# A two-layer graph network on one core: X1T of the first layer evicted in two halves

**Trace summary.** How to read it: one execution, slowest core, us unless ns; L and a number is a source line. 1 busy time by engine, 2 the same in 40 slices (tenths; PEclk the granted TensorE clock), 3 DMA queues, 4 the chain that set the end, 5 groups by cost and what they waited for, 6 DMA issues and landing times.

```text
span 1031.0 us, 16823 instructions
## 1 busy us (share of the span) xinstructions
PE 938.3 (91%) x4861; PEld 655.3 (64%) x4861; DVE 549.5 (53%) x1653; ACT 635.5 (62%) x1377; POOL 699.7 (68%) x743
## 2 busy tenths in 40 slices
PE   0599999999999999659999999999999999999997
PEld 0466666666666666436766766666666666666674
DVE  3799999999999999312222232232222322222322
ACT  0499999999999999714444444444444444444443
POOL 2777666666666667467777777777777777777710
PEclk9999999999999999959999999999999999999999
DMA  4569888888888887576877677777777776786762
GB/s 116 131 196 253 242 253 235 241 239 251 233 245 233 251 248 223 188 195 151 248 230 211 200 218 233 236 209 206 228 241 207 208 211 214 225 231 212 213 198 103
DMA packets 259740, 221.80 MB, mean 215 GB/s; under 512 B 66220, under 2 KB 229488, under 8 KB 259648
## 3 DMA queue, kind: packets, MB, share of 16 engines
q1 hardware_dynamic: 236464, 175.10, 57.9%
q0 software_dynamic: 22144, 45.40, 15.6%
q10 hardware_dynamic: 1040, 0.22, 0.1%
HBM read 143.56 MB, written 77.07 MB: 214 GB/s over the span
## 4 chain that ended last, share of the span: by engine, by line
PE 39%; POOL 35%; issue 12%; ACT 6%; DMA 4%; DVE 1%; POOLq 0%; ACTq 0%
POOL YG L457 20%; POOL YS L449 14%; PE ps L696 11%; PE ps L709 9%; ACT X1T L638 5%; PE pw L688 5%; PE ps L704 4%; DMA YG<-h_scratch,pair_windows 4%; PE ps L700 2%; PE ps L750 2%; PE pw L772 2%; PE ps L745 1%; POOL XG L440 1%; PE pw L788 1%; ACT H L613 1%
## 5 line engine op out<-in xcount | busy, mean ns | idle before, releaser
L440 POOL DMA_INDIRECT XG<-in_x_dram,pair_windows x245 | 244.3, 997 | 126.1 <-issue 73.4
L457 POOL DMA_INDIRECT YG<-h_scratch,pair_windows x245 | 247.4, 1010 | 87.5 <-issue 72.6
L449 POOL DMA_INDIRECT YS<-h_scratch,pair_windows x196 | 191.3, 976 | 62.2 <-issue 59.3
L582 DVE TENSOR_TENSOR XR<-ZR,XR 128x1024 f32<-128x1024 f32 x49 | 60.1, 1227 | 281.4 <-DMA XR<-x1t_scratch 248.7
L601 ACT ACTIVATE H<-XD,NMR,RX 128x128 f32<-128x128 f32 x392 | 163.9, 521 | 3.1 <-DVE NMR L508 3.1
L648 ACT ACTIVATE ZR<-ps,c_cols 128x1024 f32<-128x1024 f32 x49 | 54.5, 1113 | 166.6 <-PE ps L755 166.6
L613 ACT ACTIVATE H<-pw,NMR,RX 128x128 f32<-128x128 f32 x392 | 141.7, 473 | 1.1 <-DVE NMR L508 1.1
L696 PE MATMUL ps<-OH,HE 128*128 128x368 f32 (+1 forms) x392 | 126.0, 465 | 0.0
L750 PE MATMUL ps<-OH,M 128*128 128x368 f32 (+1 forms) x392 | 124.0, 459 | 0.0
L750 PEld LDWEIGHTS ps<-OH,M 128*128 128x128 f32 x392 | 74.5, 190 | 55.9 <-issue 23.4
L564 DVE TENSOR_SCALAR OHT<-DB,consts_sb 128x64 f32<-128x64 f32 x98 | 21.9, 272 | 155.7 <-DMA DB<-in_dst_dram 150.0
(11 more groups left out here) (94 smaller groups left out, 1571.8 us busy)
## 6 DMA issues: line engine op xcount, KB each, us to landing
XD<-in_x_dram SPq DMA_DIRECT2D x49, 512.0 KB, 4.3
x1t_scratch<-X1T SPq DMA_DIRECT2D x49, 512.0 KB
h_scratch<-H SPq DMA_DIRECT2D x49, 512.0 KB
YD<-h_scratch SPq DMA_DIRECT2D x49, 512.0 KB, 6.0
XR<-x1t_scratch SPq DMA_DIRECT2D x49, 512.0 KB
out_dram<-XR SPq DMA_DIRECT2D x49, 512.0 KB, 7.0
EA<-in_eaT_dram SPq DMA_DIRECT2D x98, 160.0 KB
XG<-in_x_dram,pair_windows POOLq DMA_INDIRECT x245
```

The costliest lines, as they stand in the source:

```text
L440: nc.gpsimd.indirect_dma_start(out=XG[:, t % G_SLOTS, c, :], out_offset=None, in_=x, in_offset=bass.IndirectOffsetOnAxis(ap=PW[:, t, c, 0: ...
L449: nc.gpsimd.indirect_dma_start(out=YS[:, t % D_SLOTS, c, :], out_offset=None, in_=h1_dram[0:min(t + 2, NB) * SUPER, :], in_offset=bass.Ind ...
L457: nc.gpsimd.indirect_dma_start(out=YG[:, t % E_SLOTS, c, :], out_offset=None, in_=h1_dram, in_offset=bass.IndirectOffsetOnAxis(ap=PW[:, t, ...
```

**Starting point.**

| what | value |
|---|---|
| median of 3 runs | 1035.79 us |
| profiled execution | 1033.14 us, span 1031.0 us |
| busy, share of the span | PE 91%, POOL 68%, ACT 62%, DVE 53% |
| first layer | from about 25 to 415 us of the span |
| L638 ACT, X1T whole, 128x1024, between 40 and 415 us | mean 1113 ns, x47, idle before 14.9 us in all |
| L623 ACT, left half of RT, 128x512, same stretch | mean 608 ns |
| L654 ACT, an eviction of 128x512 in the second layer | mean 687 ns, x49 |

**Reference program.**

```python
h = jnp.maximum(_layernorm(x, axis=-1), 0.0)
# layer 0: rst = (1 + eps) * h + segment_sum(h[src], dst);  x = x + rst @ W + b
x = x + _L0_gnn_ref(h, L0_gnn_W, L0_gnn_b, L0_gnn_eps, src, dst)
h = jnp.maximum(_layernorm(x, axis=-1), 0.0)
# layer 1: msg = relu([h[dst], h[src], edge_attr, u] @ W1.T + b1), summed per dst
#          x = x + relu([h, sum, u] @ W2.T + b2)
x = x + _L1_gnn_ref(h, edge_index, edge_attr_128, L1_gnn_u, batch0, ...)
```

**Change tried.** A semaphore z_left is added. TensorE signals the left half of z by it and the right half by z_made. ScalarE evicts each half on its own, each with a signal, so that x1t_ready counts two for a block. TensorE waits for the first count before the first four transposes of X1T and for the second before the last four. The store of X1T waits for both.

```diff
@@ fast_sync
-                        sp.wait_ge(x1t_ready, t + 1)
+                        sp.wait_ge(x1t_ready, 2 * t + 2)
@@ fast_scalar
                     if 0 <= i < NB:
-                        act.wait_ge(z_made, i + 1)
                         if i >= S_SLOTS:
                             act.wait_ge(x1t_stored[i % S_SLOTS], 16 * (i // S_SLOTS))
-                        nc.scalar.activation(X1T[:, i % S_SLOTS, :], ps[1][:, :], ACT.Identity,
-                                             bias=K[:, C_B0:C_B0 + 1]).then_inc(x1t_ready, 1)
+                        for half in range(2):
+                            act.wait_ge(z_made if half else z_left, i + 1)
+                            at = slice(half * HALF, (half + 1) * HALF)
+                            nc.scalar.activation(X1T[:, i % S_SLOTS, at], ps[1][:, at], ACT.Identity,
+                                                 bias=K[:, C_B0:C_B0 + 1]).then_inc(x1t_ready, 1)
@@ fast_tensor
-                        pe.wait_ge(x1t_ready, t + 1)
                         if t >= 2:
                             pe.wait_ge(h1_ready, t - 1)
                         for j in range(CHUNKS):
+                            if j % 4 == 0:
+                                pe.wait_ge(x1t_ready, 2 * t + 1 + j // 4)
                             last = nc.tensor.matmul(ps[2 + t % 2][:, j * P:(j + 1) * P],
...
                         for half in range(2):
                             pe.wait_ge(rt_right if half else rt_left, i + 1)
                             at = slice(half * HALF, (half + 1) * HALF)
-                            last = nc.tensor.matmul(ps[1][:, at], w0s[:, :], RT[:, at], start=False, stop=True,
-                                                    skip_group_check=True)
-                        last.then_inc(z_made, 1)
+                            nc.tensor.matmul(ps[1][:, at], w0s[:, :], RT[:, at], start=False, stop=True,
+                                             skip_group_check=True).then_inc(z_made if half else z_left, 1)
...
-                pe.wait_ge(x1t_ready, NB)
+                pe.wait_ge(x1t_ready, 2 * NB)
```

More of the change, by code:

```diff
@@ L322, in gnn_kernel @@
             rt_right = sem("rt_right")
+            z_left = sem("z_left")
             z_made = sem("z_made")
```

**Forecast.** The prediction took a TensorE chain with one ScalarE eviction to set the 7.98 us first-layer block, then VectorE at about 7.85 us; about 0.13 us a block over 48 blocks gives 6.2 us, hence 1029.8 us, range 1025 to 1034.5 us.

**Outcome.** Faster: a run takes 0.88% less time than it did.

The changed kernel takes 1025.99 us (median of 4 runs, 1025.2 to 1027.67), the kernel before 1035.37 us in the same comparison (4 runs, 1034.02 to 1038.21): a ratio of 0.9912, with an interval of 0.9888 to 0.9935. That is 9.4 us less, where 6.2 us were forecast; 1029.8 us was the forecast and 1025 to 1034.5 us its range. The profiled execution of the changed kernel took 1027.67 us, the longest of its four, with a span of 1025.7 us.

What follows compares the result with a forecast made beforehand.

Steps and rivals of the forecast that it cites:

- the loop through TensorE: First layer: the chain through TensorE and one ScalarE eviction sets the 7.98 us block; TensorE stands 0.33 us before transposing X1T.
- it has room: ScalarE loses a few hundredths, gains the 0.33 us it waited; its next H must wait for NMR, at 213.75, anyway.
- TensorE alone does not set the pace: First layer: idle 0.33 us before X1T transposes goes; 16 us over 48 blocks only if TensorE alone set the pace.
- VectorE sets the pace afterwards: First layer: VectorE, busy 156.93 of 160 us, then sets the pace at about 7.85 us a block.
- What VectorE gives back: Its only real wait for TensorE, before the RT copy, gives back about 0.13 us a block.
- The count of blocks: First layer: 48 blocks, each gaining the same, give 6.2 us.
- The price on ScalarE: Evicting X1T in two halves costs ScalarE a few hundredths of a us on the second instruction.
- The way to a slower kernel: Halves of 0.69 us hold ScalarE until 214.24 or later, next H up to 0.06 us later: about 1039 us; slower 0.05.

**Why the prediction was right, and where its size was off.**

**The main cause.** The gain of 9.4 us (1035.37 to 1025.99 us) comes from ScalarE starting X1T on the left half of z, 0.21 us after the start of SD in place of 0.67 us, without waiting for the right half. With the left eviction made to wait for all of z again (two evictions, transposes still begun with the first half) the kernel took 1045.61 us, 11.2 us more than the kernel before at 1034.37 us. With only TensorE's transposes made to wait for both halves again it took 1026.62 us, no different from the change as a whole. So of the three parts the early signal brings the gain, the second eviction is its price, and the finer wait of TensorE was not needed.

**How it acts.** In the kernel before, a block of 7.98 us was closed by two loops at once: X1T, its transposes, the neighbours, the x transposes, z, X1T through TensorE; and X1T, H1, H, RT copy, z, X1T through ScalarE. Further lines of one block of that kernel:

```profile
210.11 1.04 PE L704 MATMUL ps<-consts_sb,XD 128*128 128x128 f32 x8
...
210.51 0.61 ACT L623 COPY RT<-ps 128x512 f32<-128x512 f32 x1
...
211.17 1.98 PE L709 MATMUL ps<-RT,w0s 128*128 128x512 f32 x4
...
213.66 1.88 DVE L528 TENSOR_SCALAR OH<-iota_n,rel,RX 128x368 f32<-128x368 f32 x5
...
214.20 2.89 ACT L613 ACTIVATE H<-pw,NMR,RX 128x128 f32<-128x128 f32 x8
...
215.49 1.42 DVE L479 BATCH_NORM_STATS2 ST<-pw 128x6 f32<-128x256 f32 x4
```

The loops meet at z: it starts at 211.17, 0.02 us after the end of TensorE's x transposes and 0.05 us after the end of ScalarE's RT copy. In the changed kernel, where the RT copy alone holds z up, z also starts 0.05 us after it (208.45 to 208.50). Both loops wait for the whole X1T after the whole z, and both are opened by the early left half: TensorE no longer stands 0.33 us before the X1T transposes, and H1 starts 1.48 us after SD (209.87 to 211.35) in place of 1.68 us (212.52 to 214.20). After that the block is as long as VectorE's own list of work, 7.79 us. The prediction named only the loop through TensorE and passed over the other; of ScalarE it said that it has room.

**TensorE alone does not set the pace: right.** The prediction held that TensorE's idle 0.33 us before the X1T transposes goes, but that not all of it (16 us) is gained. It went from there and came back as 0.39 us before z, where TensorE now waits for ScalarE's RT copy.

**VectorE sets the pace afterwards: right, against the look of the profile.** ScalarE is busy 159.96 of 160 us and the chain of work that ended last names no other engine. But with ScalarE's work cut by 0.22 us a block (four of the eight H1 evictions made for half of the features only) the block stayed at 7.79 us, ScalarE waited 0.21 us for VectorE's NMR, and the kernel took 1024.53 us. With VectorE's work cut (statistics of XD over half of the features) the block fell to 7.68 us and the kernel took 1019.97 us. ScalarE's own work is thus only about 0.11 us a block behind VectorE's.

**What VectorE gives back: too small.** This is the term that was mis-sized. The prediction gave VectorE one real wait for TensorE, ahead of the RT copy, worth about 0.13 us a block. In the two blocks compared here it was 0.19 us, and the starts of VectorE's instructions show where it came from:

| from the start of ... to the next | before, us | after, us |
|---|---|---|
| statistics of pw (x1) | 1.34 | 1.33 |
| statistics of XD, to the RT copy | 1.46 | 1.34 |
| RT copy | 0.61 | 0.59 |
| statistics of XG | 1.12 | 1.11 |
| HE | 0.99 | 0.98 |
| RS, RX, NMR | 0.63 | 0.64 |
| OH, to the statistics of pw | 1.83 | 1.80 |
| sum, one block | 7.98 | 7.79 |

The wait ahead of the RT copy gave 0.12 us, close to the forecast. But it was not the only wait. The statistics of pw read what TensorE's X1T transposes write; in the kernel before these end at 215.45 by the chain of work, and the statistics started at 215.49, 0.05 us before the end of OH, where 0.08 us before is what an unheld start shows (0.03 us). The RT copy that starts without a wait is also recorded shorter, 0.66 against 0.69 us (0.02 us). The rest is a hundredth here and there.

The count of blocks was off too, the other way. The sum gave the same to each of 48 blocks, but from the first RT copy to the sixth the two kernels take the same 39.6 us. The next four blocks gain 0.12 us each and the later ones 0.18 us. One interval near the end gains 0.8 us (7.97 to 7.17 us), where VectorE has no statistics of XD left to take. That makes 8.2 us, against 6.2 us forecast; that the two errors partly cancel is luck. The 9.4 us between the medians have an interval of 6.7 to 11.6 us, so what lies beyond the 8.2 us is not located. The forecast's own subtraction (1035.79 less 6.2) gives 1029.6 us, not 1029.8 us, which changes nothing.

**The price on ScalarE: too small, and without effect.** The prediction gave the second instruction "a few hundredths". From the start of X1T to the start of H1 it was 1.01 us before (213.19 to 214.20). With two evictions it is 1.18 us where VectorE's work is cut and nothing holds ScalarE up, and 1.15 us where both wait for all of z: 0.14 to 0.17 us more. This fits the durations: an eviction of 512 columns takes 699 ns in the mean and one of 1,024 takes 1113 ns, so two small ones take 285 ns more than the large one, and their overlap of 0.13 us (1.27 us for both in the timeline) takes part of that back. The Trainium skill, page "ScalarE: Activation LUTs", section "What ACT_TABLE_LOAD costs", gives 280 ns and 0.833 ns a column for an instruction with a bias column, and an overlap of 93 ns between neighbours; an estimate from it is 707 and 1133 ns, and 0.19 us for the split. The trace is close to it in the durations (699 ns, 1113 ns) and a little below it in the split (0.14 to 0.17 us). ScalarE could pay it, since X1T began 0.46 us sooner after SD.

**The way to a slower kernel: did not happen.** The prediction's slower case had two halves of 0.69 us each that hold ScalarE until 214.24 or later, so that H1 starts up to 0.06 us later. By its own rows that does not follow: the whole X1T held ScalarE until 214.30 (213.19 + 1.11), which is later. The halves did take 0.70 us each, but they overlap and end 1.48 us after the start of SD (210.08 + 1.27 - 209.87), where the whole X1T ended 1.78 us after it (214.30 - 212.52).

**What to carry to other kernels.**

Splitting an eviction pays when the first part can start while its engine would otherwise stand waiting, and only if the producer signals that part: here the split was worth 9.4 us with the signal, and cost 11.2 us without it. Before forecasting such a gain, line up the starts of every engine's instructions over one block: the engine with the least slack in that list says how far the block can fall, and a place where it starts later than it does behind an unheld neighbour can be a wait, even where the profile shows no idle time. When two engines are both full, neither busy shares nor the chain of work that ended last need say which one sets the pace; taking a little work from each does.

**What the runs showed of the hardware that was not expected.**

ScalarE's recorded durations became longer in the one run in which nothing held it up, though its starts did not move apart. With VectorE's statistics of XD cut to half of the features, SD was recorded at 0.47 us in place of 0.33 us, the RT copy at 0.75 us in place of 0.60 us, and H from XD at a mean of 641 ns in place of 516 ns; yet from the start of H1 to the start of H from XD it is 2.74 us (216.34 to 219.08), as in the kernel before. The durations grew block by block: SD was 0.33 us at its sixth record and 0.47 us at its tenth, while VectorE's RT copies came every 7.62 to 7.68 us. ScalarE's busy time there is 160.00 of 160 us, with less time for a block than before. Why the records grow is not shown. So starts, not durations, were used for the sums above.
